# Masked attention with the softmax division moved ahead of the transposes

### What does this kernel compute?

```python
def _L0_xattn_ref(query, keys, values, mask, Wq, bq, Wk, bk, Wv, bv, Wo, bo):
    q = (query @ Wq.T + bq).reshape(N, Lq, HEADS, HEAD_DIM).transpose(0, 2, 1, 3)
    k = (keys @ Wk.T + bk).reshape(N, Lk, HEADS, HEAD_DIM).transpose(0, 2, 1, 3)
    v = (values @ Wv.T + bv).reshape(N, Lk, HEADS, HEAD_DIM).transpose(0, 2, 1, 3)
    energy = jnp.einsum('bhqd,bhkd->bhqk', q, k)
    energy = jnp.where(mask[:, None, None, :] == 0, jnp.float32(-1e+20), energy)
    attention = jax.nn.softmax(energy / np.sqrt(HEAD_DIM), axis=-1)
    out = jnp.einsum('bhqk,bhkd->bhqd', attention, v)
    out = out.transpose(0, 2, 1, 3).reshape(N, Lq, EMBED)
    return out @ Wo.T + bo
...
    x = x + _L0_xattn_ref(_layernorm(x, axis=-1), ctx_1024, ctx_1024, mask_BxS2_ik0, ...)
```

### What was edited?

ScalarE's exponential also accumulates the row sums; VectorE inverts the two sums of each step; POOL multiplies the step's probabilities by them in place, and TensorE's transposes wait for that. The products with ones, the picking of their results, the large reciprocal and POOL's scaling of the output are gone, and the picked output now has two buffers.

```diff
     v = mem.sb("v", [P, 2, 2 * KT, D])
     prob = mem.sb("prob", [P, 2, PAIRS, CTX])
     row_min = mem.sb("row_min", [P, 2, PAIRS])
-    ones = mem.sb("ones", [P, ROWS])
+    row_sum = mem.sb("row_sum", [P, 2, PAIRS])
+    inv_sum = mem.sb("inv_sum", [P, 2, PAIRS])
     probT = mem.sb("probT", [P, PER_BATCH, 2, KT, P])
     parity = mem.sb("parity", [P, 2])
-    o_sb = mem.sb("o", [P, 2, DH, 2, S])
-    oT = mem.sb("oT", [P, DH, P])
+    oT = mem.sb("oT", [P, 2, DH, 2, S])
 
     w_loaded = mem.sem("w_loaded")
     w_turned = mem.sem("w_turned")
...
                                    qT[:, part].bitcast(F32).rearrange("p h b q -> p (h b) q").unsqueeze(2).to_broadcast([P, 2 * DH, 2, S]),
                                    parity[:, :].unsqueeze(1).unsqueeze(3).to_broadcast([P, 2 * DH, 2, S]), ALU.mult).then_inc(q_spread, 1)
 
-        def scale_o(u):
-
-            pool.wait_ge(inv_ready, u + 1)
-            if positive(u):
-                pool.wait_ge(y_mm, u + 1)
-            pool.tensor_tensor(oT[:, :, :], o_sb[:, VALUE].rearrange("p h b q -> p h (b q)"),
-                               o_sb[:, SUM].rearrange("p h b q -> p h (b q)"), ALU.mult).then_inc(o_scaled, 1)
+        def scale_probs(u, t):
+            b, s = t // PER_BATCH, t % PER_BATCH
+            pool.wait_ge(inv_ready, u * STEPS + t + 1)
+            probs = prob[:, b, s * 2:s * 2 + 2, :]
+            pool.tensor_tensor(probs, probs, inv_sum[:, b, s * 2:s * 2 + 2].unsqueeze(2).to_broadcast([P, 2, CTX]), ALU.mult).then_inc(prob_ready, 1)
 
         def add_bias(u, k):
 
...
             pool.tensor_tensor(x_res[:, k, :], x_res[:, k, :], out_bias[:, :], ALU.add).then_inc(bias_added, 1)
 
         def body(u, k, first, last):
+            scale_probs(u, 3)
             if not last:
                 read_mask(u + 1, 1 - k)
-            if not first:
-                scale_o(u - 1)
+            scale_probs(u, 4)
+            scale_probs(u, 5)
             if not last:
                 spread(u + 1, 1 - k)
+            scale_probs(u, 6)
+            scale_probs(u, 7)
+            if not last:
+                scale_probs(u + 1, 0)
                 if has_second(u):
                     inverse_std(u + 2)
                     normalise(u + 2, k)
+                scale_probs(u + 1, 1)
+                scale_probs(u + 1, 2)
             add_bias(u, k)
 
-        pool.wait_ge(pool_set, 4)
+        pool.wait_ge(pool_set, 3)
         inverse_std(0)
         normalise(0, 0)
         read_mask(0, 0)
...
         inverse_std(1)
         normalise(1, 1)
         pool.wait_ge(prep_step, 3)
+        for t in range(3):
+            scale_probs(0, t)
         units(pool, body)
-        scale_o(UNITS - 1)
 
     @block.tensor
     def _(pe):
...
                                        w_kv[:, 1, part_w, ih, :], start=(i == 0 and ih == 0), stop=(i == 2 and ih == DH - 1))
             mm.then_inc(v_ready, 1)
 
-        def project_o(u):
-
-            pe.wait_ge(o_scaled, u + 1)
+        def project_o(u, k):
+
+            pe.wait_ge(o_picked, u * 4 + 4)
             for ih in range(DH):
-                mm = pe.matmul(ring[0][:, 0:D], oT[:, ih, :], wT[:, O, ih, :], start=(ih == 0), stop=(ih == DH - 1))
+                mm = pe.matmul(ring[0][:, 0:D], oT[:, k, ih].rearrange("p b q -> p (b q)"), wT[:, O, ih, :], start=(ih == 0), stop=(ih == DH - 1))
             mm.then_inc(y_mm, 1)
 
         def scores(u, k, b):
...
         def turn_probs(u, t):
             g = u * STEPS + t
             b, s = t // PER_BATCH, t % PER_BATCH
-            pe.wait_ge(exp_done, g + 1)
+            pe.wait_ge(prob_ready, g + 1)
             if t > 0 or positive(u):
 
                 pe.wait_ge(turn_copied, g)
...
             if hf == 0 and (b == 1 or positive(u)):
 
                 pe.wait_ge(o_picked, u * 4 + b * 2)
-            for what in (VALUE, SUM):
-                at = (what * DH + hf) * P
-                for kt in range(KT):
-                    for r in range(ROW):
-                        p = hf * ROW + r
-                        lhs = v[:, k, b * KT + kt, p * ROWS:(p + 1) * ROWS] if what == VALUE else ones[:, :]
-                        mm = pe.matmul(heads[r * ROWS:(r + 1) * ROWS, at:at + P], lhs,
-                                       probT[:, p // 2, p % 2, kt, :], start=(kt == 0), stop=(kt == KT - 1))
+            for kt in range(KT):
+                for r in range(ROW):
+                    p = hf * ROW + r
+                    mm = pe.matmul(heads[r * ROWS:(r + 1) * ROWS, hf * P:(hf + 1) * P], v[:, k, b * KT + kt, p * ROWS:(p + 1) * ROWS],
+                                   probT[:, p // 2, p % 2, kt, :], start=(kt == 0), stop=(kt == KT - 1))
             mm.then_inc(heads_ready, 1)
 
         def body(u, k, first, last):
...
             if not first:
                 if not last:
                     pe.wait_ge(k_copied, nxt * 2 + 1)
-                project_o(u - 1)
+                project_o(u - 1, 1 - k)
 
             turn_probs(u, 6)
             attend(u, k, 2)
...
             act.wait_ge(min_found, u * STEPS + t + 1)
             for i in range(2):
                 p = s * 2 + i
-                ins = act.activation(prob[:, b, p, :], prob[:, b, p, :], ACT.Exp, bias=row_min[:, b, p:p + 1], scale=-1.0)
+                ins = act.activation(prob[:, b, p, :], prob[:, b, p, :], ACT.Exp, bias=row_min[:, b, p:p + 1], scale=-1.0,
+                                     accum_out=row_sum[:, b, p:p + 1])
             ins.then_inc(exp_done, 1)
 
         def copy_turned(u, t):
...
             dve.wait_ge(ctx_hi, v_ * DH + h + 1)
             low(ctxT[:, LO, h, :], ring[h][:, :], ctxT[:, HI, h, :]).then_inc(in_copied, 1)
 
-        def pick(u, b):
+        def invert(u, t):
+            b, s = t // PER_BATCH, t % PER_BATCH
+            dve.wait_ge(exp_done, u * STEPS + t + 1)
+            dve.reciprocal(inv_sum[:, b, s * 2:s * 2 + 2], row_sum[:, b, s * 2:s * 2 + 2]).then_inc(inv_ready, 1)
+
+        def pick(u, k, b):
 
             dve.wait_ge(heads_ready, u * GROUPS + (b + 1) * DH)
-            if b == 0 and positive(u):
-
-                dve.wait_ge(o_scaled, u)
-            src = heads[:, :].rearrange("p (w h o q) -> p w h o q", w=2, o=2, q=S)
-            for what in (VALUE, SUM):
-                ins = dve.tensor_scalar(o_sb[:, what, :, b, :], src[:, what, :, 0, :], parity[:, 0:1], None, ALU.mult)
-            ins.then_inc(o_picked, 1)
+            src = heads[:, 0:D].rearrange("p (h o q) -> p h o q", o=2, q=S)
+            dve.tensor_scalar(oT[:, k, :, b, :], src[:, :, 0, :], parity[:, 0:1], None, ALU.mult).then_inc(o_picked, 1)
 
             dve.wait_ge(o_picked, u * 4 + b * 2 + 1)
-            for what in (VALUE, SUM):
-                ins = dve.scalar_tensor_tensor(o_sb[:, what, :, b, :], src[:, what, :, 1, :], parity[:, 1:2], o_sb[:, what, :, b, :],
-                                               ALU.mult, ALU.add)
-            ins.then_inc(o_picked, 1)
-
-        def invert(u):
-
-            dve.wait_ge(o_picked, (u + 1) * 4)
-            sums = o_sb[:, SUM].rearrange("p h b q -> p (h b q)")
-            dve.reciprocal(sums, sums).then_inc(inv_ready, 1)
+            dve.scalar_tensor_tensor(oT[:, k, :, b, :], src[:, :, 1, :], parity[:, 1:2], oT[:, k, :, b, :], ALU.mult, ALU.add).then_inc(o_picked, 1)
 
         def finish(u, k):
             dve.wait_ge(bias_added, u + 1)
...
         def body(u, k, first, last):
             copy_turned(u, 0)
             find_min(u, k, 3)
+            invert(u, 2)
             if not first:
-                pick(u - 1, 1)
-                invert(u - 1)
+                pick(u - 1, 1 - k, 1)
+            invert(u, 3)
             if not last:
                 for h in range(DH):
                     ctx_lo(u + 1, h)
             find_min(u, k, 4)
             find_min(u, k, 5)
+            invert(u, 4)
             if not last:
                 q_lo(u + 1)
+            invert(u, 5)
             find_min(u, k, 6)
             copy_turned(u, 4)
             if not last:
                 k_lo(u + 1, 1 - k, 0)
-            pick(u, 0)
+            invert(u, 6)
+            pick(u, k, 0)
             find_min(u, k, 7)
             if not last:
                 k_lo(u + 1, 1 - k, 1)
             if not last and has_second(u):
                 ln_stats(u + 2, k)
+            invert(u, 7)
             if not first:
                 finish(u - 1, 1 - k)
             if not last:
-                for t in range(3):
-                    find_min(u + 1, 1 - k, t)
+                find_min(u + 1, 1 - k, 0)
+                find_min(u + 1, 1 - k, 1)
+                invert(u + 1, 0)
+                find_min(u + 1, 1 - k, 2)
+                invert(u + 1, 1)
 
         dve.wait_ge(pool_set, 3)
         dve.tensor_reduce(parity[:, :], head_mask[:, :].rearrange("p (r o) -> p o r", o=2), AX.X, ALU.add).then_inc(prep_step, 1)
```

(15 more changed lines are left out.)

### What does the profiler show before the change?

The page is one execution under the profiler, slowest core; times in us unless marked ns, Lnnn a source line. Parts: engine busy times, 40 slices in busy tenths (PEclk is TensorE's granted clock), DMA queues, the critical chain, the costliest instruction groups (busy, mean ns, idle before and its releaser), DMA issues. The chain is left out here.

```text
span 3617.4 us, 92745 instructions
## 1 busy us (share of the span) xinstructions
PE 3324.7 (92%) x36223; PEld 2810.4 (78%) x36223; DVE 2498.8 (69%) x5518; ACT 2002.1 (55%) x3929; POOL 861.5 (24%) x798
## 2 busy tenths in 40 slices
PE   8999999699999999999997889899899899697699
PEld 6888888588888888888886778778778778563498
DVE  5777777677767777777775368767777777574643
ACT  5777777554545545554553256667666666442344
POOL 4344443343433333343333000000000000021010
PEclk9999999899999999999999889999999999898799
DMA  2121221200000000000001611111111101262300
GB/s 73 64 65 54 64 65 43 73 1 6 0 7 0 6 0 6 6 0 6 0 18 59 218 40 38 43 49 37 43 49 37 52 33 46 94 195 77 97 24 24
DMA packets 113414, 163.76 MB, mean 45 GB/s; under 512 B 9483, under 2 KB 87776, under 8 KB 110064
## 3 DMA queue, kind: packets, MB, share of 16 engines
q1 hardware_dynamic: 87792, 107.36, 9.5%
q10 hardware_dynamic: 25344, 52.44, 4.1%
HBM read 126.74 MB, written 33.03 MB: 44 GB/s over the span
## 5 line engine op out<-in xcount | busy, mean ns | idle before, releaser
L1048 POOL TENSOR_TENSOR wide_prob<-wide_prob,wide_inv_sum 128x1024 f32<-128x1024 f32 x256 | 484.8, 1894 | 773.8 <-DVE wide_inv_sum L1336 773.8
L1238 ACT ACTIVATE wide_prob<-wide_score,wide_neg_max 128x1024 f32<-128x1024 f32 x256 | 285.5, 1115 | 447.8 <-DVE wide_neg_max L1331 447.8
L1109 PEld LDWEIGHTS wide_pv<-wide_probT,wide_v 128*128 128x128 f32 x3072 | 407.5, 192 | 32.3 <-issue 12.2
L1301 DVE TENSOR_TENSOR wide_probT<-wide_turn,wide_probT 128x512 fp32r<-128x512 f32 x512 | 353.7, 691 | 105.9 <-ACT wide_probT L1257 98.6
L1109 PE MATMUL wide_pv<-wide_probT,wide_v 128*128 128x256 f32 x3072 | 424.4, 288 | 2.3 <-DVE wide_oT L1301 2.3
L1082 PE MATMUL wide_score<-wide_kT,wide_qT 128*128 128x512 f32 x1536 | 424.3, 412 | 0.0
L1328 DVE TENSOR_REDUCE wide_row_max<-wide_score 128x1 f32<-128x1024 f32 x256 | 313.4, 1224 | 104.1 <-PE wide_score L1082 104.1
L641 ACT ACTIVATE mask_prob<-mask_prob,mask_row_min 128x256 f32<-128x256 f32 x512 | 232.2, 503 | 161.6 <-DVE mask_row_min L730 161.6
L1257 ACT ACTIVATE wide_probT<-wide_turn 128x512 fp32r<-128x512 f32 x512 | 278.6, 599 | 74.3 <-PE wide_turn L1095 74.2
L1082 PEld LDWEIGHTS wide_score<-wide_kT,wide_qT 128*128 128x128 f32 x1536 | 271.6, 190 | 57.0 <-DVE wide_qT L1301 10.0
L1095 PE MATMUL wide_turn<-const_ident,wide_prob 128*128 128x128 f32 x2048 | 280.9, 275 | 29.0 <-DVE wide_probT L1301 17.0
(11 more groups left out here) (327 smaller groups left out, 6922.4 us busy)
## 6 DMA issues: line engine op xcount, KB each, us to landing
cell_w_stage<-cell_weights ACTq DMA_DIRECT2D x24, 1280.0 KB, 5.5
mask_ctx<-in_ctx SPq DMA_DIRECT2D x32, 512.0 KB, 4.0
ctx_ctx<-in_ctx SPq DMA_DIRECT2D x32, 512.0 KB, 4.5
mask_mask<-in_mask_BxS_ik SPq DMA_DIRECT2D x32, 256.0 KB, 4.1
mask_x_ln<-in_x SPq DMA_DIRECT2D x32, 128.0 KB, 2.1
mask_x_res<-in_x SPq DMA_DIRECT2D x32, 128.0 KB, 2.0
x_after<-mask_x_res ACTq DMA_DIRECT2D x32, 128.0 KB, 1.7
wide_x_all<-x_after SPq DMA_DIRECT2D x8, 512.0 KB, 8.5
```

Source lines behind the costliest of these rows:

```text
L1048: pool.tensor_tensor(prob[:, s, :], prob[:, s, :], inv_sum[:, s:s + 1].to_broadcast([P, KEYS]), ALU.mult).then_inc(prob_ready, 1)
L1109: mm = pe.matmul(pv_ps[:, hf, :], v[:, par, a, kb, :], probT[:, hf, b, kb, :], start=(kb == 0 and i == 0), stop=(kb == KB - 1 and i == 2))
L1238: act.activation(prob[:, s % 2, :], score[:, s % 2, :], ACT.Exp, bias=neg_max[:, s % 2:s % 2 + 1], scale=SHARP, accum_out=row_sum[:, s % 2 ...
L1301: return dve.tensor_tensor(dst, src, hi.bitcast(F32), ALU.subtract)
```

### How fast was the old version?

| | |
|---|---|
| median of 3 runs | 3615.17 us |
| profiled execution | 3619.19 us, span 3617.4 us |
| busy over the span: TensorE, its weight loads | 92%, 78% |
| VectorE, ScalarE, POOL | 69%, 55%, 24% |
| one unit of the stage | 19.45 us |

### Did it help?

Run time went up by 3.1%.

The kernel with the change takes 3726.69 us (median of 4 runs, 3720.99 to 3731.73) against 3614.56 us: ratio 1.0308, 95% interval 1.0294 to 1.0321, 112 us slower. From one scores group to the same one a unit later, over 24 units in the middle of the stage, the traces show 19.48 us before and 22.84 us after, 3.36 us more. The loss lies in this stage: of the 101.8 us between the two profiled executions (3619.19 and 3720.99 us), the stage's last addition to `x` ends 99.8 us later (655.25 and 755.04 us).

A forecast was written before the change was run, and what follows sets the result against it. A loop through POOL was to bound the kernel: 14.65, 2.1, 1.9 and 0.5 us give 19.2 us, with hand-overs 20.5 us a unit. 32 units times 1.1 us lose 35 us: 3652 us, range 3590 to 3700.

The forecast's parts named there:

- Slower: Whole kernel: the change makes it slower, 3652 us, range 3590 to 3700; chance 0.70, against faster 0.21, within 0.2% 0.09.
- 35 us of loss: TensorE stalls about 3 us a unit, less 1.84 us saved: 32 units times 1.1 us lost.
- a dozen hand-overs: Between engines in the loop through POOL: some dozen, estimated 0.1 us each, taking 19.2 us to 20.5 us a unit.
- The saving on TensorE: Four groups of 16 products with ones removed, 0.46 us each: TensorE loses 1.84 us, could run a unit in 17.6 us.
- the other side: POOL runs far enough ahead that TensorE still sets the pace: 32 times 1.84 us won, 3556 us; faster 0.21.
- The scalings' price: Eight scalings of 128x512 on POOL, 1.02 us each; the old 0.73 us scaling goes; POOL holds 15.7 us a unit.
- the loop that was to set the pace: Through POOL: its work without scaling 7, 14.65 us, then transposes 6, scores, exponential 0, inversion; 20.5 us with hand-overs.
- 0.5 us for read-out and inversion: In the loop, after exponential 0: an estimated 0.5 us to read out the sums and invert them.
- The stalls: TensorE waits about 3 us a unit, ahead of transposes 1, 4 and 6.
- The read-outs: ScalarE reads out 16 sums a unit, for which it has room at 13.93 us busy.

### Why the kernel became slower, and where the prediction went wrong

**The main cause** is the place of the normalisation in POOL's program. The change set a scaling that waits for the softmax ahead of a normalisation that does not, and TensorE's transposes of the normalised input stand on TensorE's path right behind the projection of the values. They wait up to 2.42 us in each unit, 51.0 us in 500 us of the stage, some 22 units. With only the normalisation and its inverse deviation put ahead of that scaling, the kernel took 3625.23 us instead of 3726.69 us: 101.5 us come back of the 112 us lost, and the wait is gone. With the order of the change kept and the scalings cut to almost nothing, it still took 3642.23 us, and TensorE still waited 1.6 us a unit for the normalisation. The Trainium skill, Perfetto Trace Analysis, section Tensor Engine Instruction (MATMUL, LD_WEIGHTS), says that ScalarE, VectorE and GpSimd (POOL here) work strictly in order; the trace agrees, with POOL idle for 2.90 us while the normalisation, whose inputs had been there since 411.51 us, stood behind the scaling.

**Slower: right, in part by luck.** The forecast was 3652 us with a range to 3700 us; it came 3726.69 us, 27 us above the range. Its 35 us of loss stood for POOL's added work. That work costs about as much, some 32 us, once the normalisation is out of the way: there, cutting the scalings to almost nothing takes the kernel from 3625.23 to 3593.52 us. But the 101.5 us that make the kernel clearly slower come from the order, which the forecast did not price. Its sum also gives a little less than it says: 1.1 us times 32 units on 3615 us is 3650 us, and 19.2 us with a dozen hand-overs of 0.1 us is 20.4 us.

**The saving on TensorE: right in size, and mostly not had.** The prediction gave 1.84 us a unit for the products with ones, 59 us, and named 3556 us as the other side. With scalings and sums left out, the small inversions still in, TensorE was busy 17.3 us a unit against 19.2 us before, 1.9 us less. But the kernel took 3570.71 us, a gain of 43 us: ScalarE's copies of the transposes then make TensorE wait 0.62 and 0.20 us a unit.

**The scalings' price: right; what they do: wrong.** A scaling took 1.04 us (1.02 forecast), POOL was busy 15.55 us a unit (15.7 forecast), and from the end of the scores to the start of scaling 0 it took 2.40 us, as forecast. The step that failed is the loop that was to set the pace, made of POOL's work and a dozen hand-overs, 20.5 us a unit; a unit took 22.84 us. POOL idles 6.9 of 22.43 us, so the loop is not its work. What was measured runs from the end of the scores to scaling 0, 2.40 us; from there by way of the normalisation to the transposes of the normalised input, 3.53 us; and from there through TensorE's program, waits included, to the next scores, 16.5 us: together 22.43 us. Of that only the 3.53 us of scaling and normalisation are POOL's. The prediction counted the normalisation only as load on POOL and never looked at who waits for it. Two smaller terms of its loop had no row behind them, 0.5 us for read-out and inversion and 0.1 us a hand-over: measured were 0.37 us from the end of the second exponential to scaling 0 (415.27 to 415.64 us), and 0.07 us of it from the inversion's end to the scaling's start.

**The stalls: one of three.** It expected TensorE to wait ahead of transposes 1, 4 and 6 of a unit. The one ahead of 6 came, 0.89 to 0.98 us; instead of the other two came the 2.42 us ahead of the normalised input's transposes and up to 0.80 us ahead of transposes 2.

**The read-outs: under-sized.** That ScalarE has room for them was read from its busy share, 13.93 of 19.45 us. It rose to 15.5 us, still far from full, but an exponential pair became 0.18 us longer, 1.09 us instead of 0.91 us, in a line of exponentials and copies that TensorE waits for. Without the sums the kernel with the change took 3690.71 us, 36 us less; with the scalings out as well, the sums cost 24.1 us (good to some 3 us).

**Where the expected gain went.** From 3570.71 us, with neither sums nor scalings, the sums bring it to 3594.80 us (+24.1), full scalings in the better order to 3625.23 us (+30.4), and the normalisation behind scaling 0 to 3726.69 us (+101.5). So even in the better order the change stays slower than before, ratio 1.0027 (1.0013 to 1.0041): sums and scalings, 54.5 us, eat the gain of 43 us, both to some 3 us. Not tried: other places for the scalings' neighbours or for ScalarE's copies. No run separates, within the 101.5 us, the wait itself from the lower clock of TensorE that comes with it (below).

### What carries over to other kernels?

When work that waits on a long chain is put into an engine's program, look at what stands behind it there, and at who waits for that: the loss can be in a neighbour that has nothing to do with the change. An engine that shows idle time ahead of the new work and a wait of the busiest engine right after it is the sign; moving independent work into that idle time costs nothing to try. And a busy share is no room: a line of operations that another engine waits for gets longer by every addition, however idle the engine is on average.

### What was not expected of the hardware?

TensorE's clock fell in the kernels with the new wait. Over 100 to 600 us the mean granted clock is 0.95 with the wait of 2.42 us a unit, 0.98 in the kernel with the same order and short scalings, where the wait is 1.6 us, and 1.00 in the kernel before and in the one with the normalisation first, which have no such wait. In the kernel after, most units show 0.92 or 0.93. Slices of one unit in which it fell; the columns are length, then busy us of TensorE, its weight loads, VectorE, ScalarE and POOL, then granted clock, DMA share and GB/s:

```profile
440.50:441.00 0.50, 0.00 (x0) 0.00 (x0) 0.00 (x0) 0.00 (x0) 0.50 (x1) 1.00 0.25 66
...
442.00:442.50 0.50, 0.33 (x3) 0.33 (x3) 0.00 (x0) 0.43 (x2) 0.47 (x1) 0.75 0.84 201
442.50:443.00 0.50, 0.50 (x4) 0.35 (x2) 0.00 (x0) 0.50 (x3) 0.00 (x0) 0.50 0.56 70
...
445.00:445.50 0.50, 0.50 (x4) 0.50 (x3) 0.44 (x2) 0.50 (x3) 0.50 (x1) 0.50 0.19 70
...
446.00:446.50 0.50, 0.50 (x8) 0.33 (x10) 0.18 (x2) 0.50 (x2) 0.50 (x1) 1.00 0.00 0
```

and the first transposes of that unit, against 0.60 us for the same four in the unit before:

```profile
442.20 1.05 PE L511 MATMUL mask_turn<-const_ident,mask_prob 128*128 128x128 f32 x4 [0.17 <-issue]
```

TensorE sits idle for 2.42 us, resumes, and about 0.6 us later runs at 0.50, that is 1.2 of 2.4 GHz, until about 445.7. The Trainium skill, TensorE: Matmul & The Clock Gate, section What's actually happening, gives these two levels for its clock gate; the trace agrees, 0.50 and 1.00, and the 0.75 and 0.93 are means over a slice or a unit in which it changes. Units without a fall have the same wait of 2.42 us, so a unit's fall is not told by the wait alone. What it costs can only be estimated from the units: the mean is 22.84 us, the shortest at 1.00 is 22.43 us, which over 32 units would be 13 us. That is rough, as other units at 1.00 took up to 22.85 us. It is part of what the better order gave back, as the clock there is 1.00.
